# Attention with the mask split between GpSimd and TensorE, and stacked query and key rows

### What is the reference?

```python
x = _ln(src) * (1.0 + scale) + shift            # scale, shift from the timestep
q, k, v = heads(x @ Wq + bq), heads(x @ Wk + bk), heads(x @ Wv + bv)
scores = einsum('bhqd,bhkd->bhqk', q / sqrt(HEAD_DIM), k) + attention_bias
scores = where(src_mask, -inf, scores)          # attention_bias: (2, 16, 2048, 2048)
ctx = einsum('bhqk,bhkd->bhqd', softmax(scores), v)
x = x + (ctx @ Wo + bo)
h = _ln(x) * g2 + beta2
x = x + (_gelu2(h @ W1 + b1) @ W2 + b2)
# then each group of four features is rotated by theta and phi
```

### Which lines change?

In phase A the columns of the q and k weights are reordered, so that four heads interleave, and each part is stored twice (four stores for a block, in place of two), so that the 128 rows that a head needs can be loaded by one transfer. In phase B GpSimd adds the penalty to columns 0 to 1855 alone; for the last 192 columns a matmul of a bf16 identity by the penalty adds it in PSUM. VectorE keeps the negated minimum form, so that its separate negation falls away, and copies quarter 3 one step later, between its two additions. The transposes go through three banks, and waits of TensorE stand ahead of other instructions. The sum of the partial contexts and the division leave phase B: the four partial contexts are stored whole (256 KB for a unit, in place of 64 KB), and GpSimd adds them in phase C, where the reciprocals are spread by transposes. In phase C the rotation of a tile is woven into the next tile, and W1 and W2 are loaded from ScalarE's queue. Phase A loads the first tile at the start. The core of the diff:

```diff
...
-                            to = k_parts if g < DB else q_parts
-                            for n, part in enumerate((part_hi, part_lo)):
-                                sp.dma_start(to[bass.ds(b * 2 + n, 1), i * P:(i + 1) * P, bass.ds(s * TOK, TOK)].rearrange("o r n -> (o r) n"),
+                            to = k_rows if g < DB else q_rows
+                            parts = (part_hi, part_lo, part_lo, part_hi) if g < DB else (part_hi, part_lo, part_hi, part_lo)
+                            for n, part in enumerate(parts):
+                                sp.dma_start(to[bass.ds(b * DB + i, 1), n * P:(n + 1) * P, bass.ds(s * TOK, TOK)].rearrange("o r n -> (o r) n"),
                                              part[:, i, :].bitcast(F32)).then_inc(stored[i], 16)
...
+    PE_MASKED = 192
+    POOL_MASKED = S - PE_MASKED
...
+        def turn_bank(t, n):
+            return bankT[(0, 1, 2, 0)[n] if t % 2 == 0 else (2, 1, 0, 2)[n]]
...
+            def of_head(rows, b, h):
+                group, member = b * DB + h // 4, h % 4
+                return rows[bass.ds(group, 1)].rearrange("o (r m) n -> (o m) r n", m=4)[bass.ds(member, 1)].rearrange("o r n -> (o r) n")
...
-                        for n, part in enumerate((0, 1, 1, 0)):
-                            sp.dma_start(keys[DH * n:DH * (n + 1), bass.ds(it % 2, 1), :].rearrange("p o n -> p (o n)").bitcast(F32),
-                                         k_parts[bass.ds(b * 2 + part, 1), bass.ds(h * DH, DH), :].rearrange("o d n -> (o d) n")).then_inc(k_in, 16)
-                    if qt == 2:
+                        sp.dma_start(keys[:, bass.ds(it % 2, 1), :].rearrange("p o n -> p (o n)").bitcast(F32),
+                                     of_head(k_rows, b, h)).then_inc(k_in, 16)
+                    if qt == 0:
                         sp.wait_ge(scored, it * R * CH + (R + QT * (1 + hh)) * CH)
-                        for n, part in enumerate((0, 1, 0, 1)):
-                            sp.dma_start(queries[DH * n:DH * (n + 1), hh, :].bitcast(F32),
-                                         q_parts[bass.ds(b * 2 + part, 1), bass.ds(h * DH, DH), bass.ds((pair * 2 + hh) * TOK, TOK)].rearrange("o d n -> (o d) n")).then_inc(q_in[hh], 16)
+                        sp.dma_start(queries[:, hh, :].bitcast(F32),
+                                     of_head(q_rows, b, h)[:, bass.ds((pair * 2 + hh) * TOK, TOK)]).then_inc(q_in[hh], 16)
...
-                        nc.gpsimd.tensor_tensor(ring[:, j, :], ring[:, j, :], penb[:, j, :], ALU.add).then_inc(masked, 1)
+                        nc.gpsimd.tensor_tensor(ring[:, j, 0:POOL_MASKED], ring[:, j, 0:POOL_MASKED], penb[:, j, 0:POOL_MASKED], ALU.add).then_inc(masked, 1)
...
-                    nc.vector.tensor_tensor_reduce(out=at, in0=scores[c][:], in1=at, scale=1.0,
-                                                   scalar=max_part[:, j, c - 1:c] if c else MASKED,
-                                                   op0=ALU.add, op1=ALU.max,
-                                                   accum_out=max_part[:, j, c:c + 1]).then_inc(added, 1)
+                    nc.vector.tensor_tensor_reduce(out=at, in0=scores[c][:], in1=at, scale=-1.0,
+                                                   scalar=low_part[:, j:j + 1] if c else -MASKED,
+                                                   op0=ALU.add, op1=ALU.min,
+                                                   accum_out=low[:, j:j + 1] if c else low_part[:, j:j + 1]).then_inc(added, 1)
             def step(it, j):
-                i = it * R + j
-                unit, hh = closing(it, j) + 1, 1 if j < QT else 0
-                dividing = j % QT == 1 and live(unit, UNITS)
                 add(it, j, 0)
+                copy_quarter(it, j, 3, 3)
                 add(it, j, 1)
-                if live(i, NT):
-                    dve.wait_ge(added, i * CH + CH)
-                    nc.vector.tensor_scalar(neg_max[:, j:j + 1], max_part[:, j, CH - 1:CH], -2.0, 0.5, ALU.mult, ALU.mult).then_inc(max_ready, 1)
-                copy_quarter(it, j, 2)
-                if dividing:
-                    dve.wait_ge(exp_done, i - 1)
-                    nc.vector.reciprocal(recip[:, hh, :], sums[:, hh * QT:(hh + 1) * QT]).then_inc(recip_ready, 1)
-                copy_quarter(it, j, 3)
-                if j % QT == 2:
-                    unit, hh = closing(it, j), 0 if j < QT else 1
-                    if live(unit, UNITS):
-                        dve.wait_ge(ctx_summed, unit + 2)
-                        dve.wait_ge(recip_ready, unit + 1)
-                        dve.wait_ge(ctx_stored[hh], it * 16)
-                        nc.vector.tensor_tensor(ctx_out[:, hh, :, :], bank_sum[:, 0:P].rearrange("p (t d) -> p t d", t=QT),
-                                                recip[:, hh, :].rearrange("p (t o) -> p t o", o=1).to_broadcast([P, QT, DH]),
-                                                ALU.mult).then_inc(ctx_normed, 1)
+                copy_quarter(it, j, 2, 2)
...
-                    act.wait_ge(max_ready, i)
-                    nc.scalar.activation(ring[:, k, :], ring[:, k, :], ACT.Exp, bias=neg_max[:, k:k + 1],
-                                         accum_out=sums[:, k:k + 1]).then_inc(exp_done, 1)
+                    k, trip = (j - 1) % R, it if j else it - 1
+                    act.wait_ge(added, i * CH)
+                    if j == 0:
+                        nc.scalar.copy(low_all[:, bass.ds(trip, 1), :].rearrange("p o n -> p (o n)"), low[:]).then_inc(low_kept, 1)
+                    nc.scalar.activation(ring[:, k, :], ring[:, k, :], ACT.Exp, bias=low[:, k:k + 1], scale=-1.0,
+                                         accum_out=column(sums_all, trip, k)).then_inc(exp_done, 1)
...
+                if j % QT == 1 and live(unit, UNITS):
+                    act.wait_ge(pv_done, PV0 + unit + 1)
+                    act.wait_ge(ctx_stored, unit * 16 + 16)
+                    nc.scalar.copy(ctxp[:], bank_ctx[:]).then_inc(ctx_copied, 1)
+                    if not known(it) or it < TRIPS:
+                        load_values(it, hh)
+                if j % QT == 2 and live(unit, UNITS):
+                    trip = it - 1
+                    act.wait_ge(ctx_copied, unit + 1)
+                    act.dma_start(ctx_scratch[bass.ds((trip // H) * 2 * H + hh * H + trip % H, 1)].rearrange("o p n -> (o p) n"),
+                                  ctxp[:]).then_inc(ctx_stored, 16)
...
-                    for n in range(CW // N):
+                for n in range(CW // N):
+                    if n == CW // N - 1:
+                        free_before_turn(it, j, c)
+                    if live(i, NT):
                         last = nc.tensor.matmul(scores[c][:, n * N:(n + 1) * N], queries[:, hh, q * P:(q + 1) * P],
                                                 keys[:, bass.ds(it % 2, 1), c * CW + n * N:c * CW + (n + 1) * N].rearrange("p o n -> p (o n)"),
-                                                start=True, stop=True)
+                                                start=True, stop=not (c == CH - 1 and n == CW // N - 1))
+                if live(i, NT):
+                    if c == CH - 1:
+                        pe.wait_ge(pen_in[j], (it // H) * 16 + 16)
+                        last = nc.tensor.matmul(scores[c][:, CW - PE_MASKED:CW], identb[:], penb[:, j, POOL_MASKED:S],
+                                                start=False, stop=True)
                     last.then_inc(scored, 1)
+            def free_before_turn(it, j, c):
+                t = it * R + j - 2
+                if live(t, NT):
+                    if c == 0:
+                        pe.wait_ge(exp_done, t + 1)
+                    else:
+                        need(pe, out_dve, t * 2 - 1)
             def turn(it, j, n):
                 t, slot = it * R + j - 2, (j - 2) % R
+                if n == 2 and live(t, NT):
+                    need(pe, out_dve, t * 2)
+                for c in range(QR):
+                    if c == 2:
+                        if n == 0 and live(t, NT):
+                            need(pe, out_act, t * 2)
+                        if n == 1:
+                            copied_before_weigh(it, j)
+                        if n == 2 and live(t, NT):
+                            pe.wait_ge(out_act, t * 2 + 1)
+                    if live(t, NT):
+                        at = (QR * n + c) * P
+                        last = nc.tensor.transpose(turn_bank(slot, n)[:, c * P:(c + 1) * P], ring[:, slot, at:at + P], ident[:])
...
-            def close(it, j):
-                unit = closing(it, j)
-                if live(unit, UNITS):
-                    pe.wait_ge(ctx_copied, unit + 1)
-                    pe.wait_ge(ctx_normed, unit + 1)
-                    for t in range(QT):
-                        last = nc.tensor.matmul(bank_sum[:, t * DH:(t + 1) * DH], ctxp[:, t * P:(t + 1) * P], sel4[:],
```

(125 more changed lines are left out.)

306 lines of the change are left out of this document (146 added, 160 removed).

### What did one profiled run look like?

The page is one execution under the profiler, slowest core; times in us unless marked ns, Lnnn a source line. Parts: engine busy times, 40 slices in busy tenths (PEclk is TensorE's granted clock), DMA queues, the critical chain, the costliest instruction groups (busy, mean ns, idle before and its releaser), DMA issues. The chain is left out here.

```text
span 3857.0 us, 64984 instructions
## 1 busy us (share of the span) xinstructions
PE 3589.8 (93%) x18848; PEld 2074.9 (54%) x18848; DVE 2561.2 (66%) x4882; ACT 1899.6 (49%) x2483; POOL 2165.7 (56%) x595
## 2 busy tenths in 40 slices
PE   6778769999999999999999999999699999999997
PEld 2334336666666666666666666666344444444443
DVE  3444449999989999899999899999322323232232
ACT  1221227777777777777777777777211111111110
POOL 0000059999989999999999999999000000000000
PEclk8889879999999999999999999999799999999999
DMA  5556489999999999999999999997511101101000
GB/s 188 169 173 201 147 288 319 315 313 312 319 348 317 316 312 312 337 331 313 317 315 313 341 319 314 317 313 271 155 22 33 22 11 33 22 22 22 11 11 11
DMA packets 327444, 822.20 MB, mean 213 GB/s; under 512 B 165376, under 2 KB 181760, under 8 KB 250624
## 3 DMA queue, kind: packets, MB, share of 16 engines
q1 hardware_dynamic: 277376, 746.44, 57.6%
q10 hardware_dynamic: 45312, 58.74, 5.6%
q0 software_dynamic: 4736, 16.78, 1.2%
HBM read 737.95 MB, written 83.89 MB: 213 GB/s over the span
## 5 line engine op out<-in xcount | busy, mean ns | idle before, releaser
L450 POOL TENSOR_TENSOR ring<-ring,penb 128x2048 f32<-128x2048 f32 x512 | 2089.4, 4119 | 599.6 <-DMA penb<-pen_scratch 542.5
L555 ACT ACTIVATE ring<-ring,neg_max 128x2048 f32<-128x2048 f32 x512 | 1029.1, 2010 | 515.4 <-DVE neg_max L520 515.4
L618 PEld LDWEIGHTS b_T<-ident,ring 128*128 128x128 f32 x8192 | 886.7, 141 | 623.5 <-ACT probT L564 427.6
L618 PE MATMUL b_T<-ident,ring 128*128 128x128 f32 x8192 | 1158.7, 281 | 1.9 <-DVE probT L492 1.3
L492 DVE COPY probT<-b_T 128x512 f32<-128x512 f32 x1024 | 668.0, 684 | 70.5 <-PE b_T L618 70.5
L506 DVE CUSTOM_DVE_ANT_0 ring<-scores,ring,max_part 128x1024 f32<-128x1024 f32 x512 | 657.6, 1284 | 74.2
L506 DVE CUSTOM_DVE_ANT_0 ring<-scores,ring 128x1024 f32<-128x1024 f32 x512 | 622.2, 1215 | 43.6 <-PE scores L601 43.6
L601 PE MATMUL scores<-keys,queries 128*128 (+1 forms) x2048 | 606.5, 418 | 46.6 <-DMA queries<-q_parts 45.4
L781 POOL TENSOR_TENSOR y_out<-rot_a,rot_b 128x512 f32<-128x512 f32 x32 | 50.3, 1572 | 1020.8 <-DVE rot_b L890 1020.0
L564 ACT COPY probT<-b_T 128x512 f32<-128x512 f32 x1024 | 542.8, 580 | 30.2 <-PE b_T L618 24.0
L634 PE MATMUL bank_ctx<-probT,values 128*32 128x512 f32 x4096 | 546.8, 607 | 0.0
(11 more groups left out here) (91 smaller groups left out, 1926.1 us busy)
## 6 DMA issues: line engine op xcount, KB each, us to landing
ring<-in_fside_Bx16xSxS SPq DMA_DIRECT2D x512, 1024.0 KB, 5.8
keys<-k_parts SPq DMA_DIRECT2D x256, 256.0 KB, 6.8
values<-v_heads ACTq DMA_DIRECT2D x128, 256.0 KB, 6.0
queries<-q_parts SPq DMA_DIRECT2D x512, 64.0 KB, 6.8
pen_scratch<-pen SPq DMA_DIRECT2D x8, 2048.0 KB, 7.2
penb<-pen_scratch SPq DMA_DIRECT2D x32, 512.0 KB, 12.3
xin<-in_x ACTq DMA_DIRECT2D x8, 1024.0 KB, 5.2
mask_in<-in_mask_Bx1xSxS_bk ACTq DMA_DIRECT2D x8, 1024.0 KB, 7.3
```

Source lines behind the costliest of these rows:

```text
L450: nc.gpsimd.tensor_tensor(ring[:, j, :], ring[:, j, :], penb[:, j, :], ALU.add).then_inc(masked, 1)
L555: nc.scalar.activation(ring[:, k, :], ring[:, k, :], ACT.Exp, bias=neg_max[:, k:k + 1], accum_out=sums[:, k:k + 1]).then_inc(exp_done, 1)
L618: last = nc.tensor.transpose(bankT[n % 2][:, c * P:(c + 1) * P], ring[:, slot, at:at + P], ident[:])
```

### How long did it take before?

| what | before |
|---|---|
| median of 3 runs | 3858.18 us |
| profiled execution | 3858.61 us, span 3857.0 us |
| TensorE busy | 3589.8 us (93%) |
| VectorE, ScalarE, GpSimd busy | 2561.2, 1899.6, 2165.7 us |
| mean granted TensorE clock | 0.965 of full |
| data moved | 822.20 MB, mean 213 GB/s |

### What happened to the run time?

The edit saved 4.7% of the run time.

The changed kernel takes 3678.86 us (3677.87 to 3680.31, 4 runs), against 3858.93 us before in the same comparison: ratio 0.9534, interval 0.9517 to 0.955, 180 us faster.

| stretch | before, us | after, us | difference |
|---|---|---|---|
| A, to the first mask addition | 519.4 | 516.7 | -3 |
| B, to the last product with the values | 2197.3 | 2040.3 | -157 |
| entry of C, to the first up matmul | 59.7 | 88.4 | +29 |
| C, to the end | 1080.6 | 1030.7 | -50 |

A forecast was written before the change was run, and what follows sets the result against it. The prediction took GpSimd's mask addition to bound phase B, with TensorE and transfers close behind and TensorE pacing afterwards. Its sum was 3858 - 46 - 30 - 15 + 5 = 3772 us, 8 in 10 between 3690 and 3838 us.

The forecast's parts named there:

- The mask on GpSimd sets the pace: Phase B before: GpSimd's mask additions, 4.12 us a step and 97% busy, set the pace; the split cuts them to 3.73 us.
- what VectorE loses: Phase B: VectorE loses the negation, the reciprocal and the division; no time saved was given for it.
- A step takes 4.12 us before: Phase B before: 68 GpSimd additions in 280 us, taken as 4.12 us a step.
- TensorE then sets the pace at about 4.03 us: Phase B after: TensorE paces steps at about 4.03 us, mask matmul 0.15 us included; 512 steps save 46 us.
- The transfers need 3.94 us a step: Phase B after: with 0.38 MB more a trip, transfers at share 1.0 need about 31.5 us a trip, 3.94 a step.
- Phase C gains 30 us by the woven rotation: Phase C: weaving takes most of TensorE's 41.6 us of waiting for the hidden tile, some 30 us.
- The beginning of phase C gains 15 us: Entry of phase C: TensorE, busy 20 of 40 us, gets its weights earlier, saving about 15 us.
- Phase A pays 5 us: Phase A: 4 MB more stores a tile fit on average but come in bursts, costing 5 us.

### Why was the prediction wrong?

It forecast 3772 us (3690 to 3838); measured were 3678.86 us. The direction was right, and the gain was 180 us in place of 86. By phases it expected -46 us for the attention phase (B), -30 for the feed-forward phase (C), -15 for the entry of C and +5 for the projections (A); the traces show -157, -50, +29 and -3.

**The main cause.** Phase B gave 157 of the 181 us between the profiled executions. The mask on GpSimd had not been its limit; it had stood close to several at once: VectorE's chain set 33.65 us a trip of eight steps, GpSimd stood at about 32.3 to 32.6, and the transfers were nearly full. The change moved all of them, and a trip became 31.62 us. The parts do not add up: with only the negation of the row maximum removed the kernel before took 3791.0 us (-69), with only the closing matmuls removed and their sum left out 3817.5 us (-43), with only the mask divided 3859.6 us (0); with all three 3774.4 us (-86). In the changed kernel, the whole mask back on GpSimd cost 65 us. With a head's keys and queries loaded by four transfers again, and the queries issued two row tiles later, it took 3904.9 us, 226 us more, which undoes the whole gain. Of phase B's 157 us the three edits together bring 84. The other 73 came with whole-head loads, a third bank and moved waits, and with them all trips are equal; with four-piece loads in the changed kernel they were uneven again, and phase B took 223 us more.

**"The mask on GpSimd sets the pace."** This step failed first. GpSimd was busy 97% of the time and yet not the limit: 188 us less of its work changed nothing. VectorE was the limit, at 93% busy in the same stretch, as its share leaves out small gaps between its instructions and 0.47 us of waiting at each closing. The prediction named what VectorE loses and put it at nothing; the negation alone was worth 69 us. A second proof came unasked: in the kernel without the closing matmuls, a division that read SBUF in place of PSUM gave VectorE 220 us more, and the kernel took 222 us longer (246 between the profiled executions).

**"A step takes 4.12 us before."** Mis-sized. I divided 280 us by 68 additions, but a count in a window holds the cut ones at its ends. From one issue of keys to the next are 33.65 us, 4.21 us a step, and with the changes of group the mean is 4.24 (2168.6 us over 511). That alone hid 45 to 60 us.

**"TensorE then sets the pace at about 4.03 us."** The step takes 3.95 us (31.62 / 8), with 0.10 us for the mask matmul where I had estimated 0.15. Part of the error is a misreading: of the four distances before I took the last, 1.17 us, from the length of the score matmuls, and to the next piece it is 1.07, so TensorE's plain step was 4.00 us and not 4.1. This term was worth 41 us (0.08 x 512). With the step of before it makes 0.26 us a step, 124 us in the 61 even trips; 33 us more came from the first trips, the changes of group and the end, for which the sum had no term. That TensorE is the pace now is read from the trace: it has no gap in 1000 us, and VectorE waits for its scores in 454 steps of some 500, where before it waited 7 times. No run took work from TensorE alone in the changed kernel.

**"The transfers need 3.94 us a step."** I scaled the share by bytes. That forecast was near in size, but wrong in its reason: at the old efficiency, 321 GB/s at 0.94, the 356 GB/s of after would be a share of 1.04. It is 0.96. In all runs with four-piece loads the rate over the share is 334 to 344 GB/s, with whole-head loads it is 368 and 371. Without whole-head loads the transfers hold the changed kernel, as the run by pieces shows. The Trainium skill, page "SBUF — State Buffer", section "Summary: rules for kernel authors", advises for a DMA-bound transfer "Use 128 partitions; one DMA, not several". This case points the same way with its 226 us, of which the queries' later place has an unknown part.

**"Phase C gains 30 us by the woven rotation."** Right in kind, 50 us measured: the 40.7 us of waiting for the hidden tile went, and the up matmuls, which had run at a granted clock of 0.98 in 3180 to 3760 us, now run at 1.00, 19 us less in their sum; against it TensorE waits 9.9 us for the spread reciprocals. No run undid the weaving alone, so this is read from the traces. Phase C took 1080 to 1081 us in each of the eight kernels with the old phase C, and 1031 to 1032 in each of the three with the new one, whatever phase B did.

**"The beginning of phase C gains 15 us."** Wrong in sign: it lost 29 us. TensorE had not waited there for the weights but 14.8 us for the contexts; now ScalarE issues the eight weight transfers (16 us) ahead of the copy that TensorE waits for, and half of the context parts queue behind the weights.

**"Phase A pays 5 us."** It gained 3; the doubled stores fit, at a share of 0.78.

### What carries over to other kernels?

Where several engines each use over 90% of a step, removing work from one can show little, and the same edit can be worth nothing or 65 us by what else is gone; so price each part against the next limit behind it, transfers included. The busiest engine need not be the limit: look for the one whose instructions follow one another with only small gaps, and that waits for no other, and test it by giving it work. Take a period from the distance of two marks, not from a count in a short window, and look what else stands in a queue before new issues are put there.

### What did the hardware show that I had not expected?

A VectorE multiplication of 128x128 with one input in PSUM took 0.28 us; with both in SBUF, beside GpSimd's additions of 4.11 us, it took 2.0 us in the mean and up to 4.25, about the length of one such addition. Beside additions of 3.74 us it took 1.6 us in the mean and up to 3.83. The Trainium skill, page "SBUF — State Buffer", section "SBUF: two separate sides", states that a VectorE operation with two SBUF inputs and a GpSimd operation that reads SBUF share a port pair, which the first to start keeps for its whole instruction. The trace agrees: the longest division follows the length of the addition.

Four transfers of 32 partitions in place of one of 128, with the queries' issued later, lowered the rate at about the same share of the transfer engines' time (0.97 and 0.96) from 356 to 324 GB/s.

Eight issues of weights, 1 MB each, kept ScalarE from other work for 16 us: the first four took 4.72 us, the last four 11.40.
